# Expert stage in four tiles per chunk, with scatters unordered within an expert and results added straight into the output

## The edit

A chunk of 490 slots is now three tiles of 128 rows and one of 106, and a row's partition is its place in the tile. The output products go in two groups on two PSUM banks, where three groups shared them in turn. VectorE copies the four metadata columns of the rows out, and GpSimd reads the copy. A chunk's scatters wait for those of the chunk before only at the first chunk of an expert. The first stage writes its part straight to the output, the scatters add into it and drop the destinations of empty slots, and the copy at the end is gone. The 64 chunks stand unrolled in place of loops.

```diff
+TILES = -(-CHUNK // 128)
+TILE = [min(128, CHUNK - 128 * m) for m in range(TILES)]
...
-        SUM = nc.dram_tensor("SUM", (N + CHUNK, E), F32).ap()
+        res = out.rearrange("b t e -> (b t) e")
...
-            def expert(e, pe, last):
-                with eng.Fori(0, PER_EXPERT // 2 - 1) as i:
-                    for pc in (0, 1):
-                        chunk(e * PER_EXPERT + 2 * i + pc, pc, i, e, pe, pe, not last)
...
-            with eng.Fori(0, EXPERTS // 2 - 1) as ep:
-                expert(2 * ep, 0, False)
-                expert(2 * ep + 1, 1, False)
-            expert(EXPERTS - 2, 0, False)
-            expert(EXPERTS - 1, 1, True)
+            for c in range(CHUNKS):
+                e, k = c // PER_EXPERT, c % PER_EXPERT
+                nxt = None if c == CHUNKS - 1 else (c + 1) // PER_EXPERT % 2
+                chunk(c, k % 2, k // 2, e, e % 2, nxt, e < EXPERTS - 1)
...
             def load_rows(c, pc):
-                sp.dma_start(rows[:, pc], BUF[bass.ds(c * CHUNK, CHUNK), :].rearrange("(p r) c -> p r c", p=R)
+                full = TILES - 1
+                sp.dma_start(rows[:, pc, 0:full], BUF[bass.ds(c * CHUNK, 128 * full), :].rearrange("(r p) c -> p r c", p=128)
                              ).then_inc(rows_in[pc], 16)
+                sp.dma_start(rows[0:TILE[full], pc, full], BUF[bass.ds(c * CHUNK + 128 * full, TILE[full]), :]).then_inc(rows_in[pc], 16)
...
                     wait_first(sp, ft_done, c)
-                    wait_first(sp, meta_ready, 2 * c)
+                    wait_first(sp, info_done, c)
                     load_rows(c + 1, 1 - pc)
...
-                sp.wait_ge(y_out[p], 80 * (CHUNKS // 2))
-            pieces = 8
-            rows_out = out.rearrange("b t e -> (b t) e")
-            for k in range(pieces):
-                part = slice(k * N // pieces, (k + 1) * N // pieces)
-                sp.dma_start(rows_out[part, :].rearrange("(q r) e -> q (r e)", q=16),
-                             SUM[part, :].rearrange("(q r) e -> q (r e)", q=16)).then_inc(out_done, 16)
-            sp.wait_ge(out_done, 16 * pieces)
+                sp.wait_ge(y_out[p], 16 * TILES * (CHUNKS // 2))
...
-                for m in range(5):
-                    r16 = rows[:, pc, m, 0:E].bitcast(F16)
+                for m, size in enumerate(TILE):
+                    r16 = rows[0:size, pc, m, 0:E].bitcast(F16)
                     for n, col in enumerate((0, 256, 128)):
-                        mm = pe.transpose(zbank[:, 512 * n + R * m:512 * n + R * m + R], r16[:, col:col + 128], id16[0:R, 0:R])
+                        mm = pe.transpose(zbank[:, 512 * n + 128 * m:512 * n + 128 * m + size], r16[:, col:col + 128], id16[0:size, 0:size])
...
                 pe.wait_ge(a_lo, 4 * c + 3)
-                for u, tiles in enumerate(((0, 1), (2, 3), (4,))):
-                    pe.wait_ge(y_ev, 3 * c + max(u - 1, 0))
+                for u, tiles in enumerate(((0, 1), (2, 3))):
+                    pe.wait_ge(y_ev, 2 * c)
                     for k in range(4):
...
-                            o = banks[0:R, 6 + (pc + u) % 2, E * n:E * n + E]
+                            o = banks[0:TILE[m], 6 + u, E * n:E * n + E]
...
                 if not (isinstance(c, int) and c < 2):
-                    wait(sc, y_out[pc], 40 * c - 40 * pc)
+                    wait(sc, y_out[pc], 8 * TILES * c - 8 * TILES * pc)
                 sc.wait_ge(meta_ready, 2 * (c + 1))
-                for u, tiles in enumerate(((0, 1), (2, 3), (4,))):
-                    sc.wait_ge(y_done, 3 * c + u + 1)
+                for u, tiles in enumerate(((0, 1), (2, 3))):
+                    sc.wait_ge(y_done, 2 * c + u + 1)
...
+                if not (isinstance(c, int) and c < 2):
+                    wait(ve, meta_ready, 2 * (c - 1))
+                ve.tensor_copy(info[:, pc], rows[:, pc, :, E:ROW]).then_inc(info_done, 1)
+                ve.wait_ge(info_done, c + 1)
                 wait(ve, first_done, 2 * c)
-                ve.tensor_tensor(isfirst[:, pc, :], rows[:, pc, :, META_SLOT], slotid[:], ALU.is_equal).then_inc(first_done, 1)
+                ve.tensor_tensor(isfirst[:, pc, :], info[:, pc, :, META_SLOT - E], slotid[:], ALU.is_equal).then_inc(first_done, 1)
...
             def chunk(c, pc, i, e, pe_, nxt, unit):
-                wait_first(po, y_ev, 3 * c + 3)
+                wait_first(po, y_ev, 2 * c + 2)
                 wait_first(po, meta_ready, 2 * (c + 1))
 
-                wait_first(po, y_out[1 - pc], 40 * (c + pc))
-                for m in range(5):
-                    po.indirect_dma_start(SUM, bass.IndirectOffsetOnAxis(ap=desti[:, pc, m, :], axis=0), yout[:, pc, m, :], None,
-                                          bounds_check=N + CHUNK - 1, oob_is_err=True, compute_op=ALU.add).then_inc(y_out[pc], 16)
+                if pc == 0 and i == 0:
+                    wait_first(po, y_out[1 - pc], 8 * TILES * (c + pc))
+                for m, size in enumerate(TILE):
+                    po.indirect_dma_start(res, bass.IndirectOffsetOnAxis(ap=desti[0:size, pc, m, :], axis=0), yout[0:size, pc, m, :], None,
+                                          bounds_check=N - 1, oob_is_err=False, compute_op=ALU.add).then_inc(y_out[pc], 16)
```

More of the change, by code:

```diff
@@ L116, in build @@
         tokid = sb("tokid", [R, 2])
-        slotid = sb("slotid", [R, 5])
+        emptyid = sb("emptyid", [R, 5])
+        slotid = sb("slotid", [128, TILES])
+        slotn = sb("slotn", [128, TILES], I32)
         empty = sb("empty", [R, 5, ROW])
@@ L180, in build @@
         hout = sb("hout", [R, 2, 2, E])
-        rows = sb("rows", [R, 2, 5, ROW])
+        rows = sb("rows", [128, 2, TILES, ROW])
         zT = sb("zT", [128, 2, 3, CHUNK], F16)
@@ L192, in build @@
         act = X[:, 0:8 * CHUNK].bitcast(F16).rearrange("p (c n k s) -> p c n k s", c=2, n=2, k=4)
[L193 to L197, removed]
+        yout = stream[:].rearrange("p a b -> p (a b)")[:, 0:2 * TILES * E].rearrange("p (c r e) -> p c r e", c=2, r=TILES)
+        isfirst = sb("isfirst", [128, 2, TILES])
+        info = sb("info", [128, 2, TILES, 4])
+        eq = sb("eq", [128, 3, TILES])
+        desti = sb("desti", [128, 2, TILES, 1], I32)
+        cw = sb("cw", [128, 2, TILES])
         banks = ctx.enter_context(nc.psum_tensor("banks", [128, 8, 512], F32))
@@ L298, in build @@
         first_done = sem("first_done")
+        info_done = sem("info_done")
         meta_step = sem("meta_step")
@@ L301, in build @@
         y_out = [sem(f"y_out{i}") for i in range(2)]
-        out_done = sem("out_done")
         block = ctx.enter_context(nc.Block())
@@ L448, in step @@
                     wait_first(sp, hout_done, 2 * (a.t + 1))
-                    sp.dma_start(SUM[bass.ds(a.t * TOK, TOK), :].rearrange("(h p) e -> p h e", p=R),
+                    sp.dma_start(res[bass.ds(a.t * TOK, TOK), :].rearrange("(h p) e -> p h e", p=R),
                                  hout[:, a.par]).then_inc(hout_out[a.par], 16)
@@ L545, in ft @@
             def ft(c, pc):
-                wait(pe, rows_in[pc], 16 * ((c - pc) // 2 + 1) if isinstance(c, int) else c * 8 + (16 - 8 * pc))
+                wait(pe, rows_in[pc], 32 * ((c - pc) // 2 + 1) if isinstance(c, int) else c * 16 + (32 - 16 * pc))
                 if not (isinstance(c, int) and c == 0):
@@ L742, in rows_y @@
                         for n, m in enumerate(tiles):
-                            o = banks[0:R, 6 + (pc + u) % 2, E * n:E * n + E]
+                            o = banks[0:TILE[m], 6 + u, E * n:E * n + E]
                             for ap, wp in ((0, 0), (1, 0), (0, 1)):
-                                mm = pe.matmul(o, act[:, pc, ap, k, R * m:R * m + R], w2t[:, pe_, wp, k, :],
+                                mm = pe.matmul(o, act[:, pc, ap, k, 128 * m:128 * m + TILE[m]], w2t[:, pe_, wp, k, :],
                                                start=(n == 0 and k == 0 and ap == 0 and wp == 0),
@@ L926, in chunk @@
                 if not (isinstance(c, int) and c < 2):
-                    wait(sc, y_out[pc], 40 * c - 40 * pc)
+                    wait(sc, y_out[pc], 8 * TILES * c - 8 * TILES * pc)
                 sc.wait_ge(meta_ready, 2 * (c + 1))
-                for u, tiles in enumerate(((0, 1), (2, 3), (4,))):
-                    sc.wait_ge(y_done, 3 * c + u + 1)
+                for u, tiles in enumerate(((0, 1), (2, 3))):
+                    sc.wait_ge(y_done, 2 * c + u + 1)
                     for n, m in enumerate(tiles):
-                        ev = sc.activation(yout[:, pc, m, :], banks[0:R, 6 + (pc + u) % 2, E * n:E * n + E], ACT.Copy,
-                                           scale=cw[:, pc, m:m + 1])
+                        size = TILE[m]
+                        ev = sc.activation(yout[0:size, pc, m, :], banks[0:size, 6 + u, E * n:E * n + E], ACT.Copy,
+                                           scale=cw[0:size, pc, m:m + 1])
                     ev.then_inc(y_ev, 1)
@@ L1250, in _ @@
```

(15 more changed lines are left out.)

## What the kernel has to compute

```python
probs = jax.nn.softmax(xf @ gate_w.T, axis=-1)
top_p, top_i = jax.lax.top_k(probs, TOP_K)                 # TOP_K = 2
w = top_p / jnp.sum(top_p, axis=-1, keepdims=True)
pos = ...                                                  # place of the token in its expert's list
keep = pos < cap
buf = zeros((E * cap + 1, Dx)).at[safe].set(x_rep)[:-1].reshape(E, cap, Dx)
z = 2.0 * buf
z = z * rsqrt(mean(z * z) + EPS) * norm_w[:, None, :]
g, u = split(einsum('ecd,ehd->ech', z, w13), 2)
y = buf + einsum('ech,edh->ecd', silu(g) * u, w2)
out = (cw[:, None] * y.reshape(E * cap, Dx)[didx]).reshape(N, TOP_K, Dx).sum(axis=1)
...
return h + ffn(layernorm(h))
```

## Baseline

| | |
|---|---|
| Time, median of 3 runs (lowest to highest) | 3831.88 us (3831.49 to 3832.48) |
| Profiled execution: its own time / its span | 3825.79 us / 3824.0 us |
| Mean granted TensorE clock | 0.974 |
| Busy over the span: PE / DVE / ACT / POOL | 91% / 76% / 71% / 59% |
| Chain that ended last: PE / DVE / issue / POOL | 35% / 32% / 14% / 11% |
| Expert stage, 3400 to 3600 us: PE / DVE / ACT / POOL busy | 186.35 / 85.30 / 102.82 / 125.69 us |

### Profiler output for the unedited kernel

The page is one execution under the profiler, slowest core; times in us unless marked ns, Lnnn a source line. Parts: engine busy times, 40 slices in busy tenths (PEclk is TensorE's granted clock), DMA queues, the critical chain, the costliest instruction groups (busy, mean ns, idle before and its releaser), DMA issues.

```text
span 3824.0 us, 103758 instructions
## 1 busy us (share of the span) xinstructions
PE 3485.4 (91%) x34976; PEld 2980.3 (78%) x34976; DVE 2890.7 (76%) x10920; ACT 2697.6 (71%) x8224; POOL 2252.3 (59%) x4063
## 2 busy tenths in 40 slices
PE   4389999999999999999999999999699999999994
PEld 2169999999999999999999999999666566666663
DVE  4469999999999999999999999999744444444441
ACT  1158888888888888888888888888555555455552
POOL 0026666666666666666666666666556566666664
PEclk8689999999999999999999999999999999999997
DMA  6582212112121212112121211211033333333335
GB/s 201 212 308 75 53 36 53 36 42 47 37 52 36 53 36 48 41 38 51 36 53 36 52 37 41 48 36 29 21 59 61 60 60 60 60 63 62 60 52 126
DMA packets 208977, 245.29 MB, mean 64 GB/s; under 512 B 37897, under 2 KB 188346, under 8 KB 204666
## 3 DMA queue, kind: packets, MB, share of 16 engines
q1 hardware_dynamic: 155258, 195.48, 19.3%
q0 software_dynamic: 53248, 43.84, 8.0%
HBM read 161.21 MB, written 87.61 MB: 65 GB/s over the span
## 4 chain that ended last, share of the span: by engine, by line
PE 35%; DVE 32%; issue 14%; POOL 11%; ACT 4%; DMA 2%; SPq 1%; POOLq 1%; ACTq 0%; DVEq 0%
POOL SUM L1375 8%; PE banks L650 8%; PE banks L606 5%; DVE PT L1018 5%; DVE L L1010 4%; DVE banks L996 4%; PE banks L588 4%; PE banks L745 3%; DVE L L1007 3%; PE banks L542 3%; PE banks L614 2%; PE banks L634 2%; PE banks L627 2%; DVE OT L1177 2%; DVE OT L1180 1%
## 5 line engine op out<-in xcount | busy, mean ns | idle before, releaser
L1288 POOL TENSOR_SCALAR P<-P,rinv,nreg 98x98 f32<-98x98 f32 (+1 forms) x1536 | 825.4, 545 | 677.9 <-DVE rinv L1035 671.6
L1375 POOL DMA_INDIRECT SUM<-stream,desti x320 | 525.2, 1641 | 348.8 <-issue 334.1
L650 PE MATMUL banks<-wo,OT 128*98 128x192 f16 x6912 | 635.5, 246 | 20.6 <-DVE OT L1180 20.1
L852 ACT ACTIVATE P<-banks,nm 98x98 f32<-98x98 f32 (+1 forms) x1536 | 569.9, 378 | 114.4 <-DVE nm L996 112.9
L606 PE MATMUL banks<-XT,L 128*98 128x98 f16 (+1 forms) x7680 | 627.9, 229 | 1.9 <-DVE L L1010 1.9
L833 ACT ACTIVATE L<-xT,q 128x196 f16<-128x196 f32 x1536 | 617.6, 452 | 9.3
L650 PEld LDWEIGHTS banks<-wo,OT 128*98 128x98 f16 x6912 | 582.3, 124 | 35.0 <-DVE OT L1180 34.6
L542 PE MATMUL banks<-zT,w13t 128*128 128x490 f16 x2560 | 573.3, 371 | 19.1 <-DVE w2t L978 11.5
L588 PE MATMUL banks<-wtok,X 96*98 96x192 f32 x2048 | 545.7, 375 | 0.7 <-DVE hbuf L1079 0.7
L1200 DVE TENSOR_TENSOR raw<-banks,raw 128x490 f32<-128x490 f32 x256 | 171.1, 668 | 481.5 <-ACT raw L893 475.3
L606 PEld LDWEIGHTS banks<-XT,L 128*98 128x98 f16 x7680 | 518.4, 125 | 2.5 <-DVE L L1010 2.1
(11 more groups left out here) (194 smaller groups left out, 6544.6 us busy)
## 6 DMA issues: line engine op xcount, KB each, us to landing
X<-x SPq DMA_DIRECT2D x384, 189.0 KB, 4.4
stream<-L_attn_wte SPq DMA_DIRECT2D x28, 1344.0 KB, 8.0
BUF<-empty SPq DMA_DIRECT2D x64, 375.2 KB
rows<-BUF SPq DMA_DIRECT2D x64, 375.2 KB
SUM<-hout SPq DMA_DIRECT2D x64, 147.0 KB
out<-SUM SPq DMA_DIRECT2D x8, 1176.0 KB, 17.6
r<-L_ffn_w SPq DMA_DIRECT2D x64, 96.0 KB
SUM<-stream,desti POOLq DMA_INDIRECT x320, 3.4
```

Of the source, the lines that this page charges most:

```text
L650: mm = pe.matmul(o, OT[:, p, op, k, R * half:R * half + R], wo[:, wp, 3 * q + k, :], start=(q == 0 and half == 0 and k == 0 and (op, wp) = ...
L852: sc.activation(P[:, h % 4, cols], banks[0:R, h % 2, cols], ACT.Exp, bias=nm[:, h % 2, half:half + 1], scale=-1.0, accum_out=sums[:, h % 4 ...
L1288: po.tensor_scalar(P[:, h % 4, cols], P[:, h % 4, cols], rinv[:, h % 4, half:half + 1], nreg[:, half:half + 1], ALU.mult, ALU.mult).then_i ...
L1375: po.indirect_dma_start(SUM, bass.IndirectOffsetOnAxis(ap=desti[:, pc, m, :], axis=0), yout[:, pc, m, :], None, bounds_check=N + CHUNK - 1 ...
```

## A guess before measuring

The prediction took TensorE's work and GpSimd's loop, coupled by the third output group, to bound each chunk. From 3831.9 us it took 128 for chunks and 31 for the copy, about 3673, put at 3680 for stalls, range 3645 to 3735 us.

## Timing with the edit

The kernel now needs 4.6% less time.

The changed kernel takes 3655.84 us (median of 4 runs, 3655.57 to 3657.04) against 3831.68 us for the kernel before (4 runs beside it): a ratio of 0.9543, 95% interval 0.9526 to 0.9559, or 176 us less. The span of the profiled execution is 3653.8 us. The profiled execution of the kernel before took 3825.79 us, so the two spans differ by some 6 us less than the two times.

What follows compares the result with a forecast made beforehand.

Steps and rivals of the forecast that it cites:

- The kernel before is held by GpSimd's loop, coupled to the third output group: Expert stage before: TensorE's 14.3 us and GpSimd's 13.9 us meet at the third group's eviction, making 15.7 us per chunk.
- TensorE needs about 13.2 us after the change: TensorE per chunk: 48 output matmuls for 60 save 1.0 us, with three transposes fewer, leaving about 13.2 us.
- 13.7 us per chunk, for a few stalls, and 7 us more on the sum: Expert stage: 13.7 us per chunk saves 64 x 2.0 = 128 us; about 3673 us was put at 3680 for stalls.
- The copy at the end is worth 31 us: End of the kernel: the copy from SUM to out falls away, about 31 us straight off the end.
- GpSimd's loop becomes 11 to 12.6 us, as a scatter of 128 rows costs between 1.65 and 2.15 us: GpSimd per chunk: four scatters for five and no third group bring its 13.9 us loop to 11 to 12.6 us.
- The wait for the previous chunk's scatters was mostly over and gives little: GpSimd's scatters: the wait was mostly over before the next scatter, so dropping it gives little; no size given.
- Register arithmetic in the waits goes as well: Waits in the chunk loop: their register arithmetic goes with the change; no size given.

## Review

### Why the prediction was right on the time and wrong on the parts

The prediction was 3680 us in a range of 3645 to 3735 us, and the time was 3655.84 us. Why the kernel got faster: TensorE's own work, 13.2 us, now sets the chunk (98% busy between 3200 and 3400 us), where GpSimd's loop held it at 15.6 us. The smaller work came from the tiles, but **most of the gain came only because GpSimd's two holds on the chunk were removed with it: the wait for the landing of the previous chunk's scatters, and the row buffer kept until the metadata had been used.** The ratios to the kernel before, each timed beside it, show this: with the tiles alone the kernel took 3821.5 us (0.9957), with everything but the dropped order 3727.4 us (0.9739), with everything but the metadata copy 3720.2 us (0.9715), with everything 3655.8 us (0.9543).

That the time came out so close was in part luck. The forecast put the gain per chunk down to the tiles and gave no price to the two holds; by the same reckoning the tiles alone should have taken 3685 to 3705 us. The time fits because the change removed both holds too.

- *The kernel before is held by GpSimd's loop, coupled to the third output group.* Right. With one of the five scatters left out, TensorE's work unchanged, the chunk fell from 15.60 to 14.54 us, close to TensorE's own 14.3.
- *TensorE needs about 13.2 us after the change.* Right: the chain of waits after the change shows 3304.74 - 3291.55 = 13.19 us from one chunk's output products to the next.
- *13.7 us per chunk, for a few stalls, and 7 us more on the sum.* Too long; the mean was 13.34 us, as TensorE stalls about once per expert, for 1.7 us, until VectorE has prepared weights. The chunks gained 142.5 us in the traces where 128 were forecast; with the 7 us this is most of the 24 us between forecast and time.
- *The copy at the end is worth 31 us.* Right: with the copy alone removed from the kernel before, the time fell by 30 us, and its trace is 29.3 us shorter behind the last chunk's first scatter. In the changed kernel that last stretch is 32.3 us shorter, with one scatter fewer in it.
- *GpSimd's loop becomes 11 to 12.6 us, as a scatter of 128 rows costs between 1.65 and 2.15 us.* Three of the four cost 1.54 to 1.62 us, the fourth, of 106 rows, 2.85. The loop itself came out right: by the measure that gave 13.9 us before, the distance of the last two chunks' first scatters, it takes 3642.31 - 3630.16 = 12.15 us, below TensorE's 13.2. What the step left out is what GpSimd waits for and what waits for GpSimd, as the next two points say.
- *The wait for the previous chunk's scatters was mostly over and gives little.* This is the step that failed. It was read from tiles of 98 rows, whose scatters land in 3.4 to 3.7 us: with the last issued 7.7 us after the first and some 0.9 us from landing to the next issue, that is a round of about 12.2 us, well within a chunk of 15.6. The scatter of 106 rows lands in about 8.3 us. Issued 5.6 us after the first, it makes a round of about 14.7 us, longer than TensorE's 13.2. Putting this wait back cost 75 us.
- *Nothing was said of the metadata copy.* This step was missing. The copy looked like a detail and has a price of its own: without it the next rows can be asked for only when GpSimd has finished the weights, and they land after the transposes are due. Undoing it cost 66 us.
- *Register arithmetic in the waits goes as well.* It does, and it is small: with loops again the kernel took 14 us more.

The parts do not add up, and should not: 75 and 66 us are prices of one hold where the other is gone. Between the tiles alone and the whole change lie 0.0414 x 3831.7 = 159 us; without the 30 us of the copy and the 14 us of the loops some 115 us are left for both holds together (an estimate, since it takes those prices as additive). Either one, put back alone, brings back more than half of that. No run put back both in the changed kernel, and none removed both from the kernel before; with its tiles TensorE's own 14.3 us would have been the floor.

### What to carry to other kernels

When work is taken off the busiest engine, list every ring that passes through the slower ones with its new length (issue, landing, release of a buffer, reload), and not only their busy time: here two such rings (loops of waits in which the last step releases the first of the next round) stood right behind TensorE's 13.2 us. With either one left in, a chunk took 14.4 to 14.5 us, and some four tenths of the gain were lost (75 and 66 us of 175). A wait that is harmless in the profile before is harmless for the transfers of that kernel; when the shape of the transfer changes, its landing has to be looked at again. Here a few small values in a large buffer were worth a copy, as a slow engine reads them late.

### What the runs showed of the hardware

The scatter of 106 rows takes far longer than one of 128 rows or of 98. Time from issue to landing in the changed kernel, one scatter each in a chunk, 128, 128, 128 and 106 rows in order of issue (last figure, us):

```profile
out<-stream,desti POOLq DMA_INDIRECT x1, 4.2
...
out<-stream,desti POOLq DMA_INDIRECT x1, 5.1
...
out<-stream,desti POOLq DMA_INDIRECT x1, 4.6
...
out<-stream,desti POOLq DMA_INDIRECT x1, 8.4
```

GpSimd's own span of it is longer too (start us, us, timeline of the changed kernel, 3280 to 3325 us):

```profile
3297.07 1.62 POOL L1374 DMA_INDIRECT out<-stream,desti  x1 [2.74 <-ACT stream L923]
3299.00 1.55 POOL L1374 DMA_INDIRECT out<-stream,desti  x1 [0.30 <-issue]
3300.86 1.54 POOL L1374 DMA_INDIRECT out<-stream,desti  x1 [0.30 <-issue]
3302.70 2.85 POOL L1374 DMA_INDIRECT out<-stream,desti  x1 [0.30 <-issue]
```

In the kernel before, 98 rows landed in 3.4 to 3.7 us. Being the last scatter of a chunk does not explain it: there the fifth took 3.65 us (median), the first 3.4.

The packets in the traces differ. In every chunk of the kernel with the tiles alone, the scatter of 106 rows has 106 packets of 768 B, one per row, and 742 of 8 B; its rows take 4.5 us to move (median). A scatter of 128 rows has 128 packets of 768 B and none of 8 B, and its rows take 1.1 us. One of 98 rows, in the kernel before, has 98 and 14, and 0.9 us. The Trainium skill, DMA: Bandwidth & Descriptors, section "Why a DMA increments its semaphore by 16 and not by 1", says that a transfer is spread over the largest number of DMA engines, up to 16, that divides the slowest dimension of both its sides, with an exception for some direct copies from GpSimd. By that rule it would be 16 engines for 128 rows, 14 for 98 and 2 for 106 (an estimate). The traces agree with it: 742 is 14 x 53 and 14 is 2 x 7, the counts that come out if each of 16 engines gets as many packets as one engine has rows, and those without rows get packets of 8 B. But a trace does not name the engine of a packet, and no run tried another size of the last tile, so this cause of the long landing is likely and not shown.

Rows whose destinations are dropped land sooner. In the changed kernel the scatter of 106 rows lands in about 5.0 us in the last two chunks of an expert, whose slots are largely empty, and in 8.0 to 8.6 us in the other six (medians by place). With the tiles alone, where rows of empty slots are added to spare rows of SUM, it took 7.9 us or more in every chunk.

The clock of TensorE fell in the kernel with the tiles alone, where TensorE idled about 1.5 us per chunk: the mean granted clock was 0.95 between 3200 and 3400 us, where the changed kernel kept 1.00. After one wait of 2.55 us for rows it was 0.66 over 5 us, part of it at 1.2 GHz instead of 2.4. Not every stall did that: with the copy of the metadata undone, TensorE stood still for 2.02 us in one chunk (3311.60 us), the next ten products of the same kind took 2.07 us, and the mean granted clock of 200 us stayed at 0.98 to 1.00.
